# A graph layer and a routed expert layer in one kernel: a variance from moments at hand, later row scatters, and four more expert tile places

**Profiler page.** How to read it: one execution, slowest core, us unless ns; L and a number is a source line. 1 busy time by engine, 2 the same in 40 slices (tenths; PEclk the granted TensorE clock), 3 DMA queues, 4 the chain that set the end, 5 groups by cost and what they waited for, 6 DMA issues and landing times.

```text
span 2630.8 us, 35973 instructions
## 1 busy us (share of the span) xinstructions
PE 2042.6 (78%) x9604; PEld 1611.8 (61%) x9604; DVE 1241.4 (47%) x4406; ACT 651.9 (25%) x1519; POOL 1810.4 (69%) x1817
## 2 busy tenths in 40 slices
PE   1678877787877877877787887877877787887698
PEld 0334444566666766756566666766756666666687
DVE  6345446445445445536445445445535445455300
ACT  4001111223213212312223223312312223223443
POOL 1777777777777777777777777777777777775111
PEclk9677678889888988989888888988988889898799
DMA  8934343564555555554554555555554554555364
GB/s 296 328 117 118 112 147 111 172 178 134 174 180 146 170 167 167 149 163 128 173 176 138 173 177 154 161 169 167 149 163 128 171 181 133 172 169 158 115 201 101
DMA packets 205012, 426.58 MB, mean 162 GB/s; under 512 B 37200, under 2 KB 122960, under 8 KB 204816
## 3 DMA queue, kind: packets, MB, share of 16 engines
q0 software_dynamic: 96768, 237.72, 32.5%
q1 hardware_dynamic: 108048, 186.54, 21.5%
HBM read 377.21 MB, written 46.90 MB: 161 GB/s over the span
## 4 chain that ended last, share of the span: by engine, by line
POOL 38%; PE 23%; issue 21%; DMA 11%; DVE 3%; ACT 2%; ACTq 1%; SPq 0%; POOLq 0%; DVEq 0%
POOL gathered L485 32%; DMA gathered<-normed_nodes,src_sb 10%; PE window L550 7%; PE up L630 6%; PE down_bank L641 6%; POOL out L506 4%; POOL expert_queues L496 3%; PE node L591 2%; PE node L573 1%; DVE n_stats L816 0%; DMA w_all<-x 0%; ACT w_all L377 0%; DVE select L770 0%; ACT xt L426 0%; PE node L583 0%
## 5 line engine op out<-in xcount | busy, mean ns | idle before, releaser
L485 POOL DMA_INDIRECT gathered<-normed_nodes,src_sb x1612 | 1548.8, 961 | 544.0 <-issue 509.3
L550 PE MATMUL window<-gathered,select 128*128 128x256 f32 x3224 | 1029.4, 437 | 420.1 <-DMA gathered<-normed_nodes,src_sb 400.2
L550 PEld LDWEIGHTS window<-gathered,select 128*128 128x128 f32 x3224 | 617.8, 213 | 707.8 <-issue 494.5
L770 DVE TENSOR_SCALAR select<-const,rel_sb,wgt_sb 128x128 f32<-128x128 f32 x1612 | 540.7, 364 | 967.2 <-PE window L550 934.5
L630 PEld LDWEIGHTS up<-xt,w_now 128*128 128x128 f32 x3264 | 453.7, 219 | 50.1 <-ACT xt L426 37.2
L630 PE MATMUL up<-xt,w_now 128*128 128x128 f32 x3264 | 462.1, 303 | 22.8 <-ACT xt L426 19.3
L641 PE MATMUL down_bank<-w_all,hid_t 128*128 x1632 | 416.9, 402 | 5.3 <-DVE y_sb L968 3.3
L641 PEld LDWEIGHTS down_bank<-w_all,hid_t 128*128 128x128 f32 x1632 | 323.9, 202 | 65.5 <-issue 19.6
L506 POOL DMA_INDIRECT out<-y_sb,x_in x102 | 164.8, 1616 | 191.7 <-DVE y_sb L970 148.2
L426 ACT ACTIVATE xt<-xt_bank,small 128x128 f32<-128x128 f32 x204 | 82.4, 454 | 844.7 <-issue 478.4
L437 ACT ACTIVATE hid_t<-up,small 128x128 f32<-128x128 f32 x816 | 232.8, 371 | 185.8 <-PE up L630 177.7
(11 more groups left out here) (138 smaller groups left out, 1183.5 us busy)
## 6 DMA issues: line engine op xcount, KB each, us to landing
w_now<-expert_w SPq DMA_DIRECT2D x102, 1024.0 KB, 7.2
gathered<-normed_nodes,src_sb POOLq DMA_INDIRECT x1612, 2.8
x_in<-expert_queues SPq DMA_DIRECT2D x102, 129.0 KB, 3.0
bias<-expert_b SPq DMA_DIRECT2D x102, 128.0 KB, 7.0
w_all<-expert_w SPq DMA_DIRECT2D x8, 1024.0 KB, 16.5
w_all<-x SPq DMA_DIRECT2D x7, 896.0 KB, 11.7
normed_nodes<-w_all SPq DMA_DIRECT2D x7, 896.0 KB, 5.5
own_terms<-w_all SPq DMA_DIRECT2D x7, 896.0 KB, 12.5
```

Source lines behind the costliest of these rows:

```text
L485: pool.indirect_dma_start(gathered[:, n % RING, :], None, x_scratch, bass.IndirectOffsetOnAxis(ap=src_sb[:, n:n + 1], axis=0)).then_inc(s_ ...
L550: nc.tensor.matmul(window[i % 2][:, 0:D], select[:, n % SELS, :], gathered[:, n % RING, :], start=(n % WINDOW == 0), stop=(n + 1 == edge_s ...
L770: dve.tensor_scalar(select[:, n % SELS, :], iota, rel_sb[:, n:n + 1], wgt_sb[:, n:n + 1], ALU.is_equal, ALU.mult).then_inc(s_select, 1)
```

**Old kernel.**

- time, median of 3 (lowest to highest): 2627.83 us (2621.9 to 2641.39)
- profiled execution, its own time: 2632.66 us
- its span: 2630.8 us
- mean granted TensorE clock: 0.869 of full speed
- TensorE busy: 2042.6 us (78%)
- VectorE busy: 1241.4 us (47%)
- ScalarE busy: 651.9 us (25%)
- GpSimd busy: 1810.4 us (69%)
- gathers, L485: 1612, mean 961 ns
- output adds, L506: 102, mean 1616 ns
- row scatters, L496: 98, mean 982 ns
- chain that ended last: GpSimd 38%, TensorE 23%, issue 21%, DMA 11%

**Task.**

```python
def reference(x, src, dst, edge_weight, ...):
    def gnn(v):                                   # v: layernormed x
        msgs = v[src] * edge_weight[:, None]
        agg = jax.ops.segment_sum(msgs, dst, num_segments=v.shape[0])
        h = agg + epsilon * v
        h = relu(layer_norm(h @ w1.T + b1, g1, beta1))       # 256 -> 512
        return relu(layer_norm(h @ w2.T + b2, g2, beta2))    # 512 -> 256

    def ffn(xt):                                  # xt: layernormed rows
        probs = softmax(xt @ Wr + br)
        top_p, top_idx = top_k(probs, 2)
        weights = top_p / top_p.sum(axis=-1, keepdims=True)
        mu = xt.mean(axis=-1, keepdims=True)
        var = ((xt - mu) ** 2).mean(axis=-1, keepdims=True)
        xn = (xt - mu) * rsqrt(var + LN_EPS)      # a second LayerNorm on xt
        xe = xn[None] * ln_g[:, None] + ln_b[:, None]
        h = gelu(einsum('end,edh->enh', xe, W1) + b1[:, None])   # 256 -> 1024
        y = einsum('enh,ehd->end', h, W2) + b2[:, None]
        return sum over the two chosen experts of weights * y

    x = x + gnn(layernorm(x))
    x = x + ffn(layernorm(x))
    return x
```

**Patch.** The second LayerNorm's mean is taken as zero and its variance as v / (v + eps), where v and 1/sqrt(v + eps) are the first one's; two statistics and two aggregates per pair are replaced by two products of 128x2. The row scatters move from step 42 to 48 after the pair's beat, and the expert tiles from 54 to 62. The second-last list gets four more places, filled if there are full tiles and with padding if not; the last list begins behind them, so there are 109 places, of which 102 always run. The last pair's steps are drawn together by a factor of 0.8, its tiles ordered from 44 on. The stores of padding behind the queues move from SyncE to ScalarE, and the spare tile of padding is stored early. An expert tile's weights are loaded ahead of its rows instead of behind them.

```diff
-FIRST_MOE = 54
+FIRST_MOE = 62
+LAST_MOE = 44
+LAST_PACE = 0.8
+MAYBE = 4
...
-        self.SURE = self.MOE - 3
...
-        self.upto[-1] = self.MOE
+        final = self.MOE - self.upto[-2]
+        self.upto[-2] += MAYBE
+        self.upto[-1] = self.upto[-2] + final
+        self.SLOTS = self.upto[-1]
+        self.SURE = self.SLOTS - 3 - MAYBE
...
-                at = self.beat[q] + FIRST_MOE
+                at = self.beat[q] + (LAST_MOE if q == self.NQ - 1 else FIRST_MOE)
...
# SyncE (all engines: every "yield at + k" of a pair becomes "yield at + pace * k",
# pace = LAST_PACE for the last pair and 1 for the others)
-                if q == NQ - 1:
-                    yield at + 37
-                    sp.wait_ge(s_ends, 1)
-                    for e in range(E):
-                        n = sp.value_load(ends[0:1, e:e + 1], min_val=0, max_val=E * CAP)
-                        sp.dma_start(queue[bass.ds(n, P), :], pad[:, :]).then_inc(s_pad_rows, 16)
+                if q == 1:
+                    yield at + pace * 27
+                    sp.wait_ge(s_ring, 1)
                     sp.dma_start(queue[E * CAP:E * CAP + P, :], pad[:, :]).then_inc(s_pad_rows, 16)
 
-            def load_slots(j):
+            def load_rows(j):
                 q = plan.pair_of[j]
-                sp.wait_ge(s_list, q + 1)
...
-                if q == NQ - 1:
-                    sp.wait_ge(s_pad_rows, 16 * (E + 1))
+                if q >= NQ - 2:
+                    sp.wait_ge(s_pad_rows, 16 if q == NQ - 2 else 16 * (E + 1))
...
+            def load_weights(j):
+                sp.wait_ge(s_list, plan.pair_of[j] + 1)
                 e = sp.value_load(expert_list[0:1, j:j + 1], min_val=0, max_val=E - 1)
...
                 yield plan.moe_beat[j] - 14
                 if j == 0:
                     sp.wait_ge(s_tables, 1)
-                load_slots(j)
+                load_weights(j)
+                yield plan.moe_beat[j] - 6
+                load_rows(j)
...
# ScalarE, pair(q)
+                if q == NQ - 1:
+                    yield at + pace * 37
+                    act.wait_ge(s_ends, 1)
+                    for e in range(E):
+                        n = act.value_load(ends[0:1, e:e + 1], min_val=0, max_val=E * CAP)
+                        act.dma_start(queue[bass.ds(n, P), :], pad[:, :]).then_inc(s_pad_rows, 16)
...
# GpSimd, pair(q)
-                        yield at + 42 + 2 * i + c
+                        if q < NQ - 1 or i + c == 0:
+                            yield at + (48 if q < NQ - 1 else 31) + 2 * i + c
...
# VectorE, pair(q)
                 normalise(nrm, xs, 2).then_inc(s_y, 1)
+                spread = n_moments[:, 1:2 * m:2]
+                chain(dve.tensor_tensor(spread, spread, n_rstd[:, 0:m], ALU.mult))
+                dve.tensor_tensor(spread, spread, n_rstd[:, 0:m], ALU.mult).then_inc(s_var, 1)
                 dve.wait_ge(s_y, q + 1)
-                moments_of(nrm)
-                yield at + 26
+                yield at + pace * 26
...
-                normalise([rows[:, r, 0, i, 0:D] for i in range(m)], nrm, 3).then_inc(s_rows, 1)
+                dve.wait_ge(s_dev, 4 * q + 4)
+                chain(dve.reciprocal(n_rstd[:, 0:m], n_rstd[:, 0:m]))
+                for i in range(m):
+                    ins = dve.tensor_scalar(rows[:, r, 0, i, 0:D], nrm[i], n_rstd[:, i:i + 1], None, ALU.mult)
+                ins.then_inc(s_rows, 1)
...
+                if last:
+                    dve.tensor_reduce(total[:, 0:1], left[:, :], AX_X, ALU.add)
...
                 if last:
-                    chain(dve.tensor_reduce(total[:, 0:1], full[:, :], AX_X, ALU.add))
-                    chain(dve.tensor_copy(tiles_used[:, :], total[:, 0:1]))
+                    chain(dve.tensor_scalar(tiles_used[:, :], total[:, 0:1], float(j0), None, ALU.add))
```

More of the change, by code:

```diff
@@ L103, in gnn_moe @@
     plan = Plan(NODES, edges, E)
-    NT, ET, W, NQ, MOE = plan.NT, plan.ET, plan.W, plan.NQ, plan.MOE
+    NT, ET, W, NQ, SLOTS = plan.NT, plan.ET, plan.W, plan.NQ, plan.SLOTS
     NG = NT // GROUP
@@ L140, in gnn_moe @@
         views = []
-        for width in (P, P, P, P, 1, 1, W, W, E, E, E * E, E, MOE - plan.upto[-2]):
+        for width in (P, P, P, P, 1, 1, W, W, E, E, E * E, E, SLOTS - plan.upto[-2]):
             views.append(const[:, at:at + width])
@@ L195, in gnn_moe @@
         row_f, exp_f = sb("row_f", [P, NEW]), sb("exp_f", [P, NEW])
-        row_list, expert_list = sb("row_list", [P, MOE], I32), sb("expert_list", [P, MOE], I32)
+        row_list, expert_list = sb("row_list", [P, SLOTS], I32), sb("expert_list", [P, SLOTS], I32)
         ends, tiles_used = sb("ends", [P, E], I32), sb("tiles_used", [P, 1], I32)
@@ L297, in pair @@
                 tiles, at = plan.pairs[q], plan.beat[q]
+                pace = LAST_PACE if q == NQ - 1 else 1
                 t, m = tiles[0], len(tiles)
@@ L304, in pair @@
                 if t + AGG < NT:
-                    yield at + 3
+                    yield at + pace * 3
                     n = min(m, NT - (t + AGG))
@@ L309, in pair @@
                     sp.dma_start(tiled(agg[:, s * D:(s + n) * D]), tile_rows(base, t + AGG, n)).then_inc(s_base[s // 2], 16)
-                yield at + 25
+                yield at + pace * 25
                 sp.wait_ge(s_x1, q + 1)
                 sp.dma_start(tile_rows(out, t, m), x_tile[:, 0:m, :]).then_inc(s_x1_stored, 16)
-                if q == NQ - 1:
-                    yield at + 37
-                    sp.wait_ge(s_ends, 1)
-                    for e in range(E):
-                        n = sp.value_load(ends[0:1, e:e + 1], min_val=0, max_val=E * CAP)
-                        sp.dma_start(queue[bass.ds(n, P), :], pad[:, :]).then_inc(s_pad_rows, 16)
+                if q == 1:
+                    yield at + pace * 27
+                    sp.wait_ge(s_ring, 1)
                     sp.dma_start(queue[E * CAP:E * CAP + P, :], pad[:, :]).then_inc(s_pad_rows, 16)
-            def load_slots(j):
+            def load_rows(j):
                 q = plan.pair_of[j]
-                sp.wait_ge(s_list, q + 1)
                 for r in range(2):
@@ L356, in _ @@
             weave([pair(q) for q in range(NQ)] + [tile_loads(j) for j in range(plan.SURE)], lambda n: None, ET)
-            for j in range(plan.SURE, MOE):
+            for j in range(plan.SURE, SLOTS):
                 more = sp.alloc_register(f"more_sp{j}")
                 sp.reg_mov(more, j)
-                with sp.If_lt(more, sp.value_load(tiles_used[0:1, 0:1], min_val=0, max_val=MOE)):
-                    load_slots(j)
+                with sp.If_lt(more, sp.value_load(tiles_used[0:1, 0:1], min_val=0, max_val=SLOTS)):
+                    load_weights(j)
+                    load_rows(j)
                     load_bias(j)
@@ L390, in pair @@
                 at, m = plan.beat[q], len(plan.pairs[q])
-                yield at + 1
+                pace = LAST_PACE if q == NQ - 1 else 1
+                yield at + pace * 1
                 act.wait_ge(s_h0t, q + 1)
                 nc.scalar.copy(h0t[:, 0:m * D], node[0][:, 0:m * D]).then_inc(s_h0c, 1)
-                yield at + 8
+                yield at + pace * 8
                 deviation(q, 0, m)
                 for half in range(2):
-                    yield at + 12 + half
+                    yield at + pace * (12 + half)
                     act.wait_ge(s_z1t, 2 * q + half + 1)
@@ L403, in pair @@
                     ins.then_inc(s_a1, 1)
-                yield at + 20
+                yield at + pace * 20
                 deviation(q, 1, m)
-                yield at + 22
+                yield at + pace * 22
                 deviation(q, 2, m)
-                yield at + 25
+                yield at + pace * 25
                 deviation(q, 3, m)
-                yield at + 27
+                yield at + pace * 27
                 act.wait_ge(s_yt, q + 1)
@@ L414, in pair @@
                 nc.scalar.copy(rows[:, q % 2, 1, 0:m, 0:D], rows[:, q % 2, 0, 0:m, 0:D]).then_inc(s_rows2, 1)
-                yield at + 31
+                yield at + pace * 31
                 act.wait_ge(s_shift, q + 1)
                 nc.scalar.activation(scores[:, 0:m * E], work[:, 0:m * E], ACT.Exp).then_inc(s_exp, 1)
+                if q == NQ - 1:
[4 more added lines that the diff above has]
+                        act.dma_start(queue[bass.ds(n, P), :], pad[:, :]).then_inc(s_pad_rows, 16)
             def scale_rows(j):
@@ L451, in _ @@
             weave([pair(q) for q in range(NQ)] + [tile_work(j) for j in range(plan.SURE)], lambda n: None, ET)
-            for j in range(plan.SURE, MOE):
+            for j in range(plan.SURE, SLOTS):
                 more = act.alloc_register(f"more_act{j}")
                 act.reg_mov(more, j)
-                with act.If_lt(more, act.value_load(tiles_used[0:1, 0:1], min_val=0, max_val=MOE)):
+                with act.If_lt(more, act.value_load(tiles_used[0:1, 0:1], min_val=0, max_val=SLOTS)):
```

(55 more changed lines are left out.)

**Outcome.** The edit saved 0.76% of the run time.

The changed kernel took 2608.82 us (median; 2605.47 to 2610.01) beside 2626.86 us of the kernel before: a ratio of 0.9924, 95% interval 0.9906 to 0.9942. It is 18 us faster, and 40 us were forecast (2588 us from 2627.8). "The tail" is the stretch from the start of the last gather to the end of the span.

What follows compares the result with a forecast made beforehand. The prediction took GpSimd to bound the edge loop and TensorE the tail: 2627.8 - 33 (loop) - 9 (tail) = 2586 us, set at 2588 us with a little of the loop's gain held back, between 2563 and 2617 us.

Steps and rivals of the forecast that it cites:

- GpSimd sets the pace of the loop, so a wait in its order is lost time: Edge loop: GpSimd's unbroken gathers set the pace, and its 47.2 us in 19 waits for slot numbers are lost to the loop.
- 33 of the 47 us: Edge loop: the part of GpSimd's slot waits counted as gained by scattering rows six edge steps later.
- allowance for TensorE holding the ring of gathers: Edge loop: TensorE has less slack and sometimes holds the gathers, so only 33 of 47 us are counted.
- The variance brings the slots about 1 us earlier: Edge loop: VectorE drops two statistics and two aggregates per pair, so slot numbers come about 1 us earlier.
- Four early places cover 13.5 us in which TensorE stood before the last list: Behind the loop: four tiles needing only the list before, 30 us of work, cover TensorE's 13.5 us of idling.
- No tile more, only four tests at the end: Behind the loop: the work itself stays, and four more conditional places are tested at the end, within 5 us given back.
- strongest way to a slower kernel: Tail: early places hold padding, pushing four real tiles into unoverlapped places, 30 us or more; about 2660 us; slower given 0.06.
- likeliest case: Whole kernel: 2588 us, the sum of 2586 us with a little of the loop's gain held back.
- three items in 5 us: Tail: 5 us given back for one tile moved from the loop, pad stores among ScalarE's activations, and four more tested places.
- 9 gained by forecast: Tail: about 9 us net gain, from 13.5 us of TensorE idling covered, with 5 us given back.

**Why the prediction was right in the loop and wrong in the tail.**

The measured gain was 18 us (2626.86 to 2608.82 us, ratio 0.9924) and 40 were forecast. The main cause of the gain is the later row scatters, which take away GpSimd's 47.2 us of waits for slot numbers. The main cause of its being less than half the forecast is one expert tile more, 103 instead of 102, at 13.7 us, beside eight stores on ScalarE at 5.7 us, while the 13.5 us that four early places were to save did not come. "The tail" is the stretch from the start of the last gather to the end.

**GpSimd sets the pace of the loop, so a wait in its order is lost time: right.** The prediction took 33 of the 47 us. The last gather starts at 2365.2 instead of 2404.8 us, 39.6 us earlier. With the scatters and the expert tiles alone moved in the kernel before, it starts 41.1 us earlier, and GpSimd's idle time in the loop is less by the same 41.1 us; that kernel took 2592.74 us (0.9854 of before). The other 6 us of the 47.2 are plain issue time of the scatters and stay. The prediction's allowance for TensorE holding the ring of gathers was too large: those waits grew from 34.7 to 40.6 us, and the plain issue time of gathers fell by as much. In the edge loop TensorE's slack was enough.

**The variance brings the slots about 1 us earlier: wrong, without weight in the sum.** With the new variance alone in the kernel before, the waits for slots were 49.8 us instead of 47.2, and the time was 0.9996 of before (0.9984 to 1.0008). VectorE does 18.6 us less work in all (1241.4 to 1222.8 us busy), but it is not what ends the loop's steps. Why the slots come no earlier was not measured; that VectorE's work is woven by edge steps and waits for TensorE's products is only argued.

**Four early places cover 13.5 us in which TensorE stood before the last list: this step failed.** With three early places, all full, or with none the kernel took the same, 0.9855 of before in both cases. There was no stand for the last list left to cover. With no early place and the stores where the change has them, TensorE waits 0 us for rows in the tail, where it waited 10.99 us before: other parts of the same change had closed the gap. More than half of it went with the later scatters and expert tiles: with these alone moved, the last list is complete 69.2 us behind the last gather instead of 74.8 us, TensorE comes to its first place 4.6 us later, and the wait for rows is 4.9 us. The other parts, among them the last pair's steps drawn together, take away the rest; with no early place the list is complete at 64.0 us. Those parts were not run one by one.

The end came no sooner for it, because TensorE then waited for other things. Between the last gather and the first place of the old last list it is idle for 24.5 of 85.4 us in the kernel before, and for 24.2 of 87.4 us with no early place. In that stretch the waits for `xt`, which ScalarE prepares and whose work the eight stores now interrupt, grew from 4.7 to 12.4 us, and waits of 4.8 and 3.4 us for the last pair's own steps came in, more than the 2.5 and 2.3 us that went. The tail stayed as long: 227.7 us beside 226.0. The prediction had treated the stand as time that only early tiles could recover, and had not asked what the other parts of the change do to it.

**No tile more, only four tests at the end: this step failed as well, and was the dearest.** Only three full tiles stood in the queues for the early places when the second-last list was drawn up (89 full tiles by the router's choices in the inputs, where the places without early ones end at 86), so the fourth early place held padding, and one real tile moved to a conditional place behind the 102 that always run. Its add comes 9.5 us after the one before it, where tiles in the steady tail are 7.48 us apart. With three early places 102 tiles run and the tail is 13.7 us shorter (229.0 instead of 242.7 us): the 9.5 us, and 4.2 us less from the last add to the end (12.5 instead of 16.7). That the taken tile leaves the tests behind it bare is the likely reason for the 4.2 us, and was not tested. The prediction had this mechanism, in its strongest way to a slower kernel, with four such places and 30 us; it gave it no share in the likeliest case.

**The pad stores on ScalarE: right in kind, too small.** They were one of three items in 5 us. The eight stores take 8.76 us of issue there, during which ScalarE turns out no `xt`, and TensorE stands 8.86 us. With them back on SyncE the tail is 5.7 us shorter, 237.0 instead of 242.7 us; 4.5 us return as a wait for a row load that stands behind the stores. Without early places the same move is worth only 2.1 us of tail. The Trainium skill, "DMA: Bandwidth & Descriptors", section "Rules for kernel authors", says that spreading DMAs over the issuing engines does not help bandwidth and only saves sequencer issue time. The traces agree as far as they reach: the eight stores took 8.70 us of issue on SyncE and 8.76 us on ScalarE, so the move shifted the same time to an engine that TensorE waits for.

**The sum.** The loop gave 39.6 us (33 forecast) and the tail took 16.7 us (9 gained by forecast): 22.9 us between the profiled executions, 18 us between the medians. As the profiled execution of the kernel before lies 5.8 us above its median, up to some 5 us of these differences may belong to that one execution. Of the tail's 16.7 us the extra place is 13.7, and 3.0 are left with three early places (229.0 beside 226.0 us). TensorE comes to the first place of the old last list 3.6 us later there, 88.9 instead of 85.3 us behind the last gather; with the stores on SyncE it comes at 83.3 us. With both costs undone, no early place and the stores on SyncE, the kernel took 2590.57 us (0.9838 of before), a tail of 225.6 us: all that is left of the change is the loop's gain, and the later scatters and expert tiles alone, at 0.9854, bring nearly all of it. The measured time lay inside the range of 2563 to 2617 us partly by luck: the loop gave more than its term and the tail, by mechanisms that the sum did not have, much less. A gain over 1% had been given 0.68, and it was 0.8%.

**What to carry to other kernels.**

Where one engine issues without a pause, every wait in its order is lost, and moving the instruction that waits a few steps back gives it back but for the issue gap that stays (here 41.1 of 47.2 us): add up that engine's waits, less 0.3 us for each here, and that is the gain. When a change puts work into an idle stretch, ask first whether another part of the same change has already closed it, and place the work by its distance from a common event (here the last gather), not by the wait that one trace showed. A wait that is gone is no gain until the idle time of the whole stretch is less: here one wait of 11.0 us went, and with the others that came and went the idle time stayed at 24 us. A slot that must run whether or not it has work pushes real work behind it when it is empty, so a reserve of such slots has to be counted by the data in the worst case, and priced at what an unoverlapped slot costs.

**What the runs showed of the hardware.**

A conditional tile behind the sure ones cost more than a tile among them. Its add came 9.5 us after the one before it, against 7.48 us for a tile in the steady tail, and with it the span ended 16.7 us after the start of the last add. Where no conditional tile ran, that was 10.1 us in the kernel before and 11.4 us in the changed kernel without early places, with three tests each, and 12.5 us with six tests. Three more untaken tests thus cost at most 2.4 us. Issuing a store whose address comes from a register, with the loading of that address, cost the issuing engine 1.0 to 1.1 us, on SyncE and on ScalarE alike (8.70 and 8.76 us for eight; 8.19 and 8.04 us in the two kernels without early places).
